# Low half of h by one scan in the decoder, and other slots for the feed-forward pieces

## What was changed

In the decoder the tanh of the o gate, and the tanh of the cell, are written to every third column of one PSUM area (`dec_mul`), whose first of three columns holds zeros. ha is written to every third column of `dec_sub`, whose other columns hold -0.5 * H_SCALE. One `tensor_tensor_scan` (state = state * mul - sub) over 24 columns then gives in its three steps a constant, the scaled o, and osc * tanh(c) - ha, which is hb; it waits for ha. The full h is computed behind it. `scaled_o` stands ahead of `cell`. TensorE takes the o gate's matmuls with ha behind the low matmuls of the other three gates. The feed-forward's pieces move by one to three slots, two VectorE pieces of the GELU are one, and the first half's ranking has other slots.

```diff
+        dec_mul = p_x[0][:, 2 * B:5 * B]
+        def third(ap, k):
+            return ap.rearrange("p (b k) -> p b k", k=3)[:, :, k]
+        dec_o, dec_tc = third(dec_mul, 1), third(dec_mul, 2)
+        dec_ha, dec_hb = third(dec_sub[:, :], 2), third(dec_out[:, :], 2)
...
-            def recur(d, net, t, par):
+            def recur(d, net, t, par, h_high=None, h_low=None):
...
                 pe.wait_ge(L["ha"][d], t + 1)
-                for g in range(4):
+                for g in range(4 if h_high is None else 3):
                     high(g)
                 pe.wait_ge(L["hb"][d], t + 1)
                 for g in range(3):
                     last = low(g)
                 last.then_inc(L["zgfi"][d], 1)
+                if h_high is not None:
+                    high(3)
                 low(3).then_inc(L["zo"][d], 1)
...
-            def step(d, t, par, zp):
+            def step(d, t, par, zp, out=None):
...
                 act.wait_ge(L["zo"][d], t + 1)
-                act.activation(G[d][:, par, 4, :], o_bank[d][:, zp * B:(zp + 1) * B], ACT.Tanh,
+                if out is not None:
+                    act.wait_ge(L["hfull"][d], t)
+                act.activation(G[d][:, par, 4, :] if out is None else dec_o, o_bank[d][:, zp * B:(zp + 1) * B], ACT.Tanh,
                                scale=Z_ACT).then_inc(L["ogate"][d], 1)
...
-                elif u == 7:
+                elif u == 9:
                     act.wait_ge(S["u_mm"], 2 * k + 2)
-                    act.activation(usq[:, :], p_b[:, 0:256], ACT.Square).then_inc(S["usq"], 1)
+                    act.activation(usq[:, :], p_b[:, 0:256], ACT.Square, scale=GELU_C ** 0.5).then_inc(S["usq"], 1)
...
+            def decoder_state(t):
+                v.wait_ge(L["tanhc"][0], t + 1)
+                v.wait_ge(L["osc"][0], t + 1)
+                v.tensor_tensor(dec_ha, osc[0][:, :], dec_tc, ALU.mult).then_inc(L["ha"][0], 1)
+                v.wait_ge(L["ha"][0], t + 2)
+                v.tensor_tensor_scan(dec_out[:, :], dec_mul, dec_sub[:, :], 0.0, ALU.mult, ALU.subtract).then_inc(L["hb"][0], 1)
+            def decoder_full(h_out):
+                v.tensor_tensor(h_out, osc[0][:, :], dec_tc, ALU.mult).then_inc(L["hfull"][0], 1)
...
-            v.memset(ha[0][:, :], 0.0).then_inc(S["zc"], 1)
-            v.memset(hb[0][:, :], 0.0).then_inc(S["zc"], 1)
-            v.wait_ge(S["zc"], 4)
+            v.memset(dec_ha, 0.0).then_inc(S["zc"], 1)
+            v.memset(dec_out[:, :], 0.0).then_inc(S["zc"], 1)
+            v.memset(third(dec_sub[:, :], 0), -0.5 * H_SCALE).then_inc(S["zc"], 1)
+            v.memset(third(dec_sub[:, :], 1), -0.5 * H_SCALE).then_inc(S["zc"], 1)
+            v.memset(dec_mul, 0.0).then_inc(S["zc"], 1)
+            v.wait_ge(S["zc"], 7)
...
-                    v.tensor_scalar(uin[:, :], usq[:, :], GELU_C, 1.0, ALU.mult, ALU.add).then_inc(S["uin"], 1)
-                elif u == 8:
-                    v.wait_ge(S["uin"], k + 1)
-                    v.tensor_tensor(uin2[:, :], uin[:, :], p_b[:, 0:256], ALU.mult).then_inc(S["uin2"], 1)
-                elif u == 9:
+                    v.scalar_tensor_tensor(uin2[:, :], usq[:, :], 1.0, p_b[:, 0:256], ALU.add, ALU.mult).then_inc(S["uin2"], 1)
+                elif u == 11:
...
                     products(0, t, u % 2)
+                    scaled_o(0, t, u % 2, dec_o)
                     cell(0, t, u % 2)
-                    scaled_o(0, t, u % 2)
-                    state_high(0, t, h_out)
-                    state_low(0, t, h_out)
+                    decoder_state(t)
+                    decoder_full(h_out)
```

More of the change, by code:

```diff
@@ L180, in build @@
         hb = [sb(f"hb{d}", [128, B], F16) for d in range(2)]
+        dec_sub = sb("dec_sub", [128, 3 * B], F16)
+        dec_out = sb("dec_out", [128, 3 * B], F16)
         zc = sb("zc", [128, 32])
@@ L191, in build @@
         usq = sb("usq", [128, 256])
-        uin = sb("uin", [128, 256])
         uin2 = sb("uin2", [128, 256])
@@ L227, in build @@
             "iseed inewton eseed enewton esq f_mm h2 fcen fsq cenc fvar varp vseed newton fbc xn "
-            "r_mm wrow u_mm usq uin uin2 uth ug y2_mm bt at ab_mm ab wc_mm wcol equal beats lead chunk16 tail_root rank keep fin out"
+            "r_mm wrow u_mm usq uin2 uth ug y2_mm bt at ab_mm ab wc_mm wcol equal beats lead chunk16 tail_root rank keep fin out"
         ).split()}
@@ L807, in inputs @@
                         last.then_inc(L["zo"][d], 1)
-            def recur(d, net, t, par):
+            def recur(d, net, t, par, h_high=None, h_low=None):
                 def high(g):
                     for part in (Ua, Ul):
-                        mm(z(g, d, par), U(part, net, g), ha[d][:, :], start=False)
+                        mm(z(g, d, par), U(part, net, g), ha[d][:, :] if h_high is None else h_high, start=False)
                 def low(g):
-                    return mm(z(g, d, par), U(Ua, net, g), hb[d][:, :], start=False)
+                    return mm(z(g, d, par), U(Ua, net, g), hb[d][:, :] if h_low is None else h_low, start=False)
                 pe.wait_ge(L["ha"][d], t + 1)
-                for g in range(4):
+                for g in range(4 if h_high is None else 3):
                     high(g)
@@ L884, in mlp @@
                 if u == 1:
+                    pe.wait_ge(L["hfull"][0], CH_T * k + (T + CH_T))
                     mm(p_t[0:D, 0:CC], A("Wo"), hist[:, :]).then_inc(S["f_mm"], 1)
@@ L888, in mlp @@
                     mm(p_small[:, 0:CC], Bc("center"), h2[:, :]).then_inc(S["fcen"], 1)
-                elif u == 3:
+                elif u == 4:
                     pe.wait_ge(S["fsq"], k + 1)
                     mm(p_a[:, 0:1], sq[:, :], Bc("mean")[:, 0:1]).then_inc(S["fvar"], 1)
-                elif u == 6:
+                elif u == 7:
                     pe.wait_ge(S["newton"], 12 * k + 12)
                     mm(p_a[:, CC:2 * CC], rstd[:, :].broadcast_to([128, 128]), A("ident")).then_inc(S["fbc"], 1)
-                elif u in (7, 8):
-                    h = u - 7
+                elif u in (8, 9):
+                    h = u - 8
                     pe.wait_ge(S["xn"], k + 1)
                     mm(p_b[:, h * 128:h * 128 + 128], Bc("w1", 65)[:, h * 128:h * 128 + 128], xn[:, :]).then_inc(S["u_mm"], 1)
-                elif u == 9:
+                elif u == 10:
                     mm(p_a[:, 256:256 + CC], Bc("wr", 65), xn[:, :]).then_inc(S["r_mm"], 1)
-                elif u == 11:
+                elif u == 13:
                     pe.wait_ge(S["ug"], k + 1)
                     mm(p_x1[:, 0:CC], A("w2a"), ug[:, 0:128], stop=False)
-                elif u == 12:
+                elif u == 14:
                     mm(p_x1[:, 0:CC], A("w2b"), ug[:, 128:256], start=False).then_inc(S["y2_mm"], 1)
-                elif u == 13:
+                elif u == CH_T:
                     pe.wait_ge(S["bt"], k + 1)
@@ L918, in dec_body @@
                         extra[u]()
-                    recur(0, 2, k * CH_T + (T + u), 0)
+                    recur(0, 2, k * CH_T + (T + u), 0, dec_ha, dec_hb)
+                if behind:
+                    mlp(CH_T, k - 1)
             rivals = wrow[0:1, :].rearrange("p (h t b) -> p h t b", h=2, b=B)
@@ L935, in _ @@
             dec_body(CHUNKS - 1, True, {4: lambda: rival_weights(0, 0, CHUNKS // 2, HALF),
-                                        11: lambda: rival_weights(1, 1, CHUNKS - 1, OLD)})
+                                        14: lambda: rival_weights(1, 1, CHUNKS - 1, OLD)})
             pe.wait_ge(L["hb"][0], 2 * T + 1)
-            for u in range(16):
-                if u == 6:
+            pe.wait_ge(S["wcol"], 2)
+            for u in range(17):
+                if u == 7:
                     pe.wait_ge(S["cenc"], CHUNKS)
@@ L948, in _ @@
                 mlp(u, CHUNKS - 1)
-                if u == 9:
+                if u == 10:
                     rival_weights(2, 1, CHUNKS, HALF)
@@ L1171, in step @@
                 act.wait_ge(L["zo"][d], t + 1)
-                act.activation(G[d][:, par, 4, :], o_bank[d][:, zp * B:(zp + 1) * B], ACT.Tanh,
+                if out is not None:
+                    act.wait_ge(L["hfull"][d], t)
+                act.activation(G[d][:, par, 4, :] if out is None else dec_o, o_bank[d][:, zp * B:(zp + 1) * B], ACT.Tanh,
                                scale=Z_ACT).then_inc(L["ogate"][d], 1)
                 act.wait_ge(L["cell"][d], t + 1)
-                act.activation(tc[d], G[d][:, 1 - par, 0, :], ACT.Tanh, scale=0.5).then_inc(L["tanhc"][d], 1)
+                act.activation(tc[d] if out is None else out, G[d][:, 1 - par, 0, :], ACT.Tanh, scale=0.5).then_inc(L["tanhc"][d], 1)
             def enc_body(c, extra=None):
@@ L1189, in mlp @@
             def mlp(u, k):
-                if u == 1:
+                if u == 2:
                     act.wait_ge(S["fcen"], k + 1)
@@ L1194, in mlp @@
                     act.copy(cen[:, :], p_small[0:D, 0:CC]).then_inc(S["cenc"], 1)
```

(47 more changed lines are left out.)

## The computation

```python
def step(carry, xw):                      # one LSTM step, hidden size 128
    h, c = carry
    z = xw + h @ U
    i, f, g, o = jnp.split(z, 4, axis=-1)
    i = jax.nn.sigmoid(i); f = jax.nn.sigmoid(f)
    g = jnp.tanh(g);       o = jax.nn.sigmoid(o)
    c = f * c + i * g
    h = o * jnp.tanh(c)
    return ((h, c), h)
...
rep = jnp.broadcast_to(latent[:, None, :], (x.shape[0], x.shape[1], 2 * H))
dec = _lstm(rep @ Wd + bd, Ud, return_sequences=True)
return dec @ Wo + bo
...
x = _layernorm(h)                         # then the feed-forward on x
weights = (jnp.einsum('bsd,do->bso', x, wr) + br)[..., 0]
_, idx = jax.lax.top_k(weights, k)        # the best 95 of 192 tokens
h = jax.nn.gelu(jnp.einsum('bkd,dh->bkh', sel, w1) + b1)
y = (jnp.einsum('bkh,hd->bkd', h, w2) + b2) * w_sel[..., None]
```

## Where the time went without the edit

| what | before |
| --- | --- |
| time, median of 3 runs | 723.7 us |
| time of the profiled execution | 724.05 us |
| its span | 722.2 us |
| TensorE matmul busy | 554.3 us (77%) |
| VectorE busy | 510.5 us (71%) |
| ScalarE busy | 316.3 us (44%) |
| granted TensorE clock, 0 to 45 us | 1.00 of full |
| granted TensorE clock, 115 us to the end | 0.50 of full (1.2 GHz) |
| one decoder step, from one tanh of the gates to the next (561.29 to 562.90 us) | 1.61 us |
| the GELU piece `uin` behind the last step | 0.29 us |
| chain that ended last: VectorE, TensorE, ScalarE | 36%, 30%, 18% |

### Its profile

How to read it: one execution, slowest core, us unless ns; L and a number is a source line. 1 busy time by engine, 2 the same in 40 slices (tenths; PEclk the granted TensorE clock), 3 DMA queues, 4 the chain that set the end, 5 groups by cost and what they waited for, 6 DMA issues and landing times.

```text
span 722.2 us, 29105 instructions
## 1 busy us (share of the span) xinstructions
PE 554.3 (77%) x10362; PEld 458.4 (63%) x10362; DVE 510.5 (71%) x3824; ACT 316.3 (44%) x2000; POOL 80.5 (11%) x275
## 2 busy tenths in 40 slices
PE   7997999888878888888876576776776776677774
PEld 5765878666777777777765455555565555555553
DVE  4787888898777777777776565665665565666577
ACT  2686555555555555555553233333333333333330
POOL 7684021000000000000000010011011011001100
PEclk9998555555555555555555555555555555555555
DMA  8990000000000000000000000000000000000001
GB/s 334 394 382 4 4 3 3 4 3 4 4 1 0 0 0 0 0 0 0 0 2 2 2 1 1 0 0 0 0 0 0 0 0 0 0 0 0 1 1 23
DMA packets 5764, 21.20 MB, mean 29 GB/s; under 512 B 2625, under 2 KB 2755, under 8 KB 3654
## 3 DMA queue, kind: packets, MB, share of 16 engines
q1 hardware_dynamic: 4134, 19.65, 6.9%
q0 software_dynamic: 768, 0.53, 0.3%
q10 hardware_dynamic: 800, 0.20, 0.1%
HBM read 19.99 MB, written 0.39 MB: 28 GB/s over the span
## 4 chain that ended last, share of the span: by engine, by line
DVE 36%; PE 30%; ACT 18%; issue 9%; POOL 5%; DMA 1%; DVEq 0%; ACTq 0%; POOLq 0%
PE zA L508 15%; ACT p_x L1175 11%; DVE prod L1503 9%; DVE G L1509 8%; DVE ha L1522 8%; ACT G L1169 6%; DVE H L1523 4%; PE p_a L508 4%; DVE hb L1528 4%; PE zB L508 2%; PE p_b L508 2%; PE p_x L508 2%; POOL emb L397 2%; PE p_t L508 2%; PE p_small L508 1%
## 5 line engine op out<-in xcount | busy, mean ns | idle before, releaser
L1175 ACT ACTIVATE p_x<-G 128x8 f32<-128x8 f32 x576 | 103.8, 180 | 217.9 <-DVE G L1509 217.9
L508 PE MATMUL zA<-ha,Ua 128*128 128x8 f16 x1149 | 113.3, 175 | 71.5 <-DVE ha L1522 68.9
L1503 DVE SCALAR_TENSOR_TENSOR prod<-G 128x16 f32<-128x16 f32 x576 | 101.0, 175 | 81.0 <-ACT G L1169 77.7
L1522 DVE TENSOR_TENSOR ha<-osc,p_x 128x8 f16<-128x8 f32 x576 | 93.6, 162 | 86.3 <-ACT p_x L1175 82.7
L508 PEld LDWEIGHTS zA<-ha,Ua 128*128 128x128 f16 x1149 | 81.5, 104 | 113.9 <-DVE ha L1522 105.6
L1169 ACT ACTIVATE G<-zA 128x24 f32<-128x24 f32 x384 | 73.0, 190 | 127.8 <-PE zA L508 125.9
L508 PE MATMUL zA<-ha,Ul 128*128 128x8 f16 x1149 | 105.3, 168 | 0.0
L1509 DVE SCALAR_TENSOR_TENSOR G<-prod 128x8 f32<-128x8 f32 x576 | 95.8, 166 | 6.6
L1515 DVE TENSOR_SCALAR osc<-G 128x8 f32<-128x8 f32 x576 | 94.2, 164 | 0.0
L508 PE MATMUL zA<-hb,Ua 128*128 128x8 f16 x1149 | 92.0, 174 | 0.5 <-DVE hb L1528 0.2
L508 PEld LDWEIGHTS zA<-ha,Ul 128*128 128x128 f16 x1149 | 85.4, 108 | 0.1
(11 more groups left out here) (296 smaller groups left out, 1585.6 us busy)
## 6 DMA issues: line engine op xcount, KB each, us to landing
X<-xg SPq DMA_DIRECT2D x8, 1024.0 KB, 9.7
XT<-xt SPq DMA_DIRECT2D x8, 1024.0 KB, 13.7
ca<-packa SPq DMA_DIRECT2D x2, 512.0 KB, 13.9
ca<-packa SPq DMA_DIRECT2D x1, 768.0 KB, 13.4
ca<-packa SPq DMA_DIRECT2D x1, 264.5 KB, 3.4
emb<-table,hidx POOLq DMA_INDIRECT x16
ca<-packa SPq DMA_DIRECT2D x1, 221.5 KB, 13.7
out<-fin SPq DMA_DIRECT2D x2, 96.0 KB, 1.9
```

The source lines that it names most:

```text
L508: return pe.matmul(o, l, r, start=start, stop=stop, skip_group_check=True)
L1175: act.activation(tc[d], G[d][:, 1 - par, 0, :], ACT.Tanh, scale=0.5).then_inc(L["tanhc"][d], 1)
L1503: v.scalar_tensor_tensor(prod[d][:, :, :], G[d][:, par, 2:4, :], 1.0, G[d][:, par, 0:2, :], ALU.add, ALU.mult).then_inc(L["prod"][d], 1)
L1522: v.tensor_tensor(ha[d][:, :], osc[d][:, :], tc[d], ALU.mult).then_inc(L["ha"][d], 1)
```

## Forecast, written ahead of the run

Each of 192 decoder steps was taken as bound by its last wait, the low half of h. A gain of 0.03 us a step, 5.8 us, with small terms cancelling, took 723.7 to about 717.5 us; range 712.5 to 723.

## On the chip

Change in run time: -0.66%.

The changed kernel took 719.2 us, the median of 4 runs (718.55 to 720.16); the kernel before, run beside it, 724.27 us. The ratio is 0.9934, with a 95% interval of 0.9911 to 0.9958: faster by 0.4 to 0.9%.

A forecast was written before the change was run, and what follows sets the result against it.

The forecast's parts named there:

- The last wait: Decoder step: TensorE waits for the low half of h, not its own matmuls; it was kept waiting some 0.03 us.
- Moving the o gate's matmuls: Decoder step: the o gate's last three matmuls come later, but its tanh stands behind the other gates' tanh anyway.
- The scan's cost: VectorE, decoder step: 24 elements in place of 8 take about 0.185 us, or 0.21 us at half the rate.
- The rival in which a column costs four times as much: Decoder scan about 0.26 us, hb 0.02 us later each step, about 727.5 us; slower by over 0.3% had chance 0.14.
- The size of the gain: Decoder: 0.03 to 0.05 us a step; 0.03 us taken, times 192 steps, 5.8 us.
- the hand-over to TensorE: Decoder step: TensorE takes up the low half 0.05 us after VectorE's operation ends.
- The o gate: Decoder step: the scaled o still fits into the cell's wait for the products; no gain of its own was given.
- The small terms: Outside the steps: the joined GELU piece gives the tail back some 0.3 us; three more memsets take about as much.
- The slots: Decoder: the fillers fit into the waits of each step; no term in the sum.

## Afterwards

### Why the prediction was right, and a third too large in its main term

Forecast was 717.5 us by a shorter step in the decoder (its own terms, 723.7 less 5.8 with two small ones that cancel, give 717.9); measured were 719.2 us. The main cause of the gain is the scan: it makes the low half of h end earlier, and that end is the last wait of each of 192 steps. With the scan alone taken back, and all else of the change left, the kernel took 723.69 us against 722.76 for the kernel before (a ratio of 1.0014, where it is 0.9934 with the scan); and when the scan was lengthened by 49 ns with columns that nobody reads, the step grew by 48 ns. In what follows, the low matmuls are TensorE's products with hb, the low half of h.

- **The last wait.** That TensorE waits for the low half of h, and not for its own matmuls, was right. The low matmuls start 0.47 us after ha in place of 0.49, with six matmuls ahead of them or with eight: with TensorE's old order put back the kernel took 718.69 us (a ratio of 0.9943). Moving the o gate's matmuls was harmless, as forecast; that it is also useless the forecast didn't say.
- **The scan's cost.** The forecast took 0.185 us at the rate of a plain VectorE operation, or 0.21 us at half of it. It takes 0.207 us. Two scans that differ by 24 columns differ by 49 ns, 2.04 ns a column, where eight more elements of a plain operation cost 9 ns, 1.1 ns each. The Trainium skill, "DVE: opcode table, instruction layouts, handler registers and perf-mode slots", section on datapath and trigger behaviour (Feedback), says that the built-in scan runs at half throughput; this trace agrees. The rival in which a column costs four times as much (0.26 us, 727.5 us in all) fell by the same number. Its price was sound: with 24 unread columns added the scan took 0.256 us and the kernel 726.95 us.
- **The size of the gain, the term of the sum that was off.** The sum took 0.03 us a step, 5.8 us in all. Measured are 1.6165 - 1.5944 = 0.022 us, 4.2 us. The parts of a step, in ns, as means over the usual steps (within 0.025 us of the median step) of the two traces:

| part of a step | before | forecast | after |
| --- | --- | --- | --- |
| start of ha to start of the subtraction that gives hb, or of the scan | 269 | 200 | 204 |
| that subtraction, or the scan | 167 | 185 to 210 | 207 |
| its end to the first low matmul | 56 | 50 | 56 |
| from there to the next tanh of the gates | 278 | unchanged | 281 |
| from that tanh to the start of ha | 846 | unchanged | 847 |

The scan starts 65 ns earlier than the subtraction did, because it no longer waits for the full h, and takes 40 ns longer: the low half comes 25 ns earlier. The forecast had 30 there, about 5 too much; most of that is the hand-over to TensorE, read as 50 ns from rows that are printed to 10 ns, where it is 56. The other 3 ns of the missing 8 were lost behind the low matmuls, and no run shows why. One cost was left out: ha is now written to every third fp16 column and takes 170 ns in place of 163, and the scan waits for it. But the forecast also took 40 ns from the end of ha to the scan, and these are 34. That the two errors nearly cancel is luck. No run changed the stride by itself.

- **The o gate.** It was right that its scaling fits into the cell's wait for the products: from the tanh of the gates to ha it is 0.84 us before and after. It gave nothing either.
- **The small terms.** The joined GELU piece was to give some 0.3 us behind the last step, and three memsets to cost as much. Behind the last tanh of the gates it is 0.15 us shorter, and no run separates the joined piece from the other moves there. With the memsets, the operation behind them starts 0.40 us after the one ahead of them (390.93 to 391.33), where it was 0.30 (390.96 to 391.26).
- **The slots.** They were taken as neutral, and in sum they are: the steps longer than the usual ones add 2.21 us to the decoder before and 2.27 after, and with the scan and TensorE's order both put back, so that the new slots are left, the kernel took 724.39 us against 722.76 before. But one of the steps got worse. In the last chunk the variance matmul moved into the slot in which the first ranking's transposes already were. Timeline of the kernel after:

```profile
679.27 0.58 PE L516 MATMUL p_a<-cb,sq 64*128 64x1 f32 x2
...
679.79 0.82 PE L941 MATMUL p_t<-ca,wrow 1*96 1x1 f32 x8
...
680.98 0.19 ACT L1183 ACTIVATE G<-zA 128x24 f32<-128x24 f32 x1 [1.35 <-PE zA L516]
```

That step takes 2.16 us, where the one with the transposes alone took 1.71 before. It cancels most of what two steps of 1.91 us gave back, which the kernel after doesn't have. In those two, ha started 0.33 us after the end of the tanh of the cell in place of 0.03 (396.37 to 396.70 in the first), and what it waited for is open.

### What to carry to other kernels

In a recurrence that nothing overlaps, find the last operand of each step, follow it back, and count only the path to it: 22 ns a step, times 192, was nearly the whole gain, and the reordered matmuls, the moved pieces and the merged operation showed no gain by themselves. A scan can do a chain of dependent small operations in one, so that the last operand need not wait for a result that is issued ahead of it; price it by its own column rate, and price the layout that it needs, as a strided write ahead of it can eat a good part of so small a gain (here 7 ns, against 22 gained). Where a gain is a few times 10 ns, take means of the starts over many steps: single rows, printed to 10 ns, gave 30 here where the means give 25. Then read the gain from the stage itself, step by step: the time of the whole kernel also holds the part ahead of it, which here differed by up to 1.5 us between the profiled kernels.

### What the runs showed of the hardware that was not expected

- A VectorE operation of 128x8 that writes fp16 to every third column takes 6 to 7 ns more than one that writes them side by side: 170 against 163 ns for ha, 173 against 167 ns for hb. From the groups of VectorE between 400 and 690 us (busy, mean ns of one, idle before), the kernel before, the kernel after, and the changed kernel without the scan:

```profile
L1522 DVE TENSOR_TENSOR ha<-osc,p_x 128x8 f16<-128x8 f32 x179 | 29.1, 163 | 29.7 <-ACT p_x L1175 29.7
L1528 DVE TENSOR_TENSOR hb<-hist,ha 128x8 f16<-128x8 f32 x168 | 28.0, 167 | 5.8
L1523 DVE TENSOR_TENSOR hist<-osc,p_x 128x8 f32<-128x8 f32 x168 | 26.1, 155 | 0.0
```

```profile
L1550 DVE TENSOR_TENSOR dec_sub<-osc,p_x 128x8 f16<-128x8 f32 x181 | 30.7, 170 | 44.5 <-ACT p_x L1191 44.5
```

```profile
L1555 DVE TENSOR_TENSOR dec_out<-hist,dec_sub 128x8 f16<-128x8 f32 x166 | 28.7, 173 | 5.7
...
L1559 DVE TENSOR_TENSOR hist<-osc,p_x 128x8 f32<-128x8 f32 x167 | 25.8, 155 | 0.0
```

  ha now also reads the tanh of the cell from every third column, but the rows speak against that as the cause: the full h (`hist`) without the scan reads the same columns, writes side by side, and takes 155 ns as before. For hb, which also reads ha from every third column, read and write are not told apart.
- The next VectorE operation that waits for nothing starts 0.12 us after the start of the 24-column scan (561.37 to 561.49), against 0.08 us after a plain operation of 8 columns (562.13 to 562.21 before); after the 48-column scan it is 0.17 to 0.18 us (563.01 to 563.19, mean 0.174). So 24 more columns hold it back by the same 50 ns by which the scan grew.
